# Which operand stands still in a recurrent fp32r product: weights or carry

### Which function is being tuned?

```python
# x: (4, 1024, 48, 48); W tap: (1024, 1024); b: (1024,)
fea = group_norm(x)                      # 32 channels a group, over the whole image
def step(carry, row):                    # carry, row: (4, 1024, 48)
    new = relu(einsum('oc,ncw->now', Wm, carry) + b) + row
    return new, new
_, ys  = scan(step, fea[row 0], fea[rows 1..47])          # downwards: 47 steps
_, ys2 = scan(step, down[47], down[0..46], reverse=True)  # upwards: 47 steps
out = x + concat(ys2, down[47:])
```

### Which lines change?

The operands change places. The carry, 128 channels x 128 columns, is now the stationary operand (`st_hi`, `st_lo`), and the matrix streams as 512 output channels at a time. The 192 columns of a row are cut into three chains of 64 columns. One stage takes two chain steps (two chains, or two that stand at different rows), so that 282 chain steps make 141 stages of 16 units; a unit is three matmuls of 512 columns. The new rows come out with columns on the partitions. VectorE adds bias and addend in pieces of 256 channels, TensorE transposes them (8 transposes of 128x128 a stage), ScalarE writes the high part and VectorE the low part of the next stationary operand. The input, the stored rows and the output lie in the new layout, the group norm's tables are per partition and group, and its statistics are taken from 1 KB pieces of rows instead of 1.5 KB. Four addend tiles (2 MB) are loaded ahead of the last statistics tile, and the first rows are loaded again behind the weights. All stages are unrolled instead of looped.

```diff
-WAVE = 5
...
+MEMBERS = ((0, 1), (2, 0), (1, 2))
+TAKEN = (0, 2, 1)
+HOMES = ((3, 1), (2, 0), (1, 2))
+SLOTS = 4
+UNITS = ((0, 0), (1, 0), (2, 0), (3, 0), (0, 1), (1, 1), (4, 0), (5, 0), (6, 0), (7, 0),
+         (2, 1), (3, 1), (4, 1), (5, 1), (6, 1), (7, 1))
+TURN_AFTER = {2: (1, 2), 4: (1, 3), 12: (0, 0), 14: (0, 1)}
...
+def steps_of(g):
+
+    lower, upper = MEMBERS[g % 3]
+    t = {(2 * g) % 3: 2 * g, (2 * g + 1) % 3: 2 * g + 1}
+    return ((lower, t[lower] // 3), (upper, t[upper] // 3))
...
+        st_hi = sb("st_hi", [P, K, SLOTS, Q], F32R)
+        st_lo = sb("st_lo", [P, K, SLOTS, Q], F32R)
+        area = [sb(f"area{a}", [P, TILE_PAIRS * C]) for a in range(2)]
+        a_ring = sb("a_ring", [P, A_OWN * C])
...
+        def turned(yt, m):
+            return bank[2 + (PIECES * yt + m // 2) % T_BANKS][:, (m % 2) * P:(m % 2 + 1) * P]
+
+        def turned_piece(yt, j, lo, hi):
+            b = bank[2 + (PIECES * yt + j) % T_BANKS]
+            return b[:, 0:PIECE].rearrange("p (m s c) -> p m s c", m=2, s=2)[:, :, lo:hi, :]
...
+        def stationary(st, g, k):
+            first = TAKEN[g % 3]
+            return st[:, k, first:first + 2, :].rearrange("p s c -> p (s c)")
...
+            for g in range(A_OWN):
+                load_addend(g)
...
+            def normalise(g):
+                pool.wait_ge(a_loaded[g % A_SLOTS], 32 * (g // A_SLOTS + 1))
+                parts = Q * sum(downs[g])
+                assert downs[g][0]
+                t = per_group(a_tile[g % A_SLOTS])[0:parts]
+                pool.tensor_tensor(t, t, table(gn_mean)[0:parts], ALU.subtract).then_inc(centred, 1)
+                pool.wait_ge(centred, g + 1)
+                pool.tensor_tensor(t, t, table(gn_rstd)[0:parts], ALU.mult).then_inc(xn_ready, 1)
...
+            def output(g):
+                n = outs.index(g)
+                pool.wait_ge(x_loaded[g % X_SLOTS], 32 * (n // X_SLOTS + 1))
+                pool.wait_ge(y_ready, y_count(g, PIECES - 1))
+                t = x_tile[g % X_SLOTS]
+                pool.tensor_tensor(t, t, y_tile[(g + 2) % Y_SLOTS], ALU.add).then_inc(out_ready, 1)
...
-            with act.Fori(0, STEPS) as s:
-                for m in range(K):
-                    act.wait_ge(psum_ready, K * s + m + 1)
-                    act.activation(act_part[:, m, :], bank[m][:, COLS:2 * COLS], ACT.Identity,
-                                   bias=bias_sb[:, m:m + 1]).then_inc(act_ready, 1)
...
+            def split_hi(yt, j):
+                act.wait_ge(t_ready, t_count(yt, j))
+                act.activation(home(st_hi, yt, j), turned_piece(yt, j, *halves(yt)), ACT.Copy).then_inc(hi_ready, 1)
+
+            for yt in range(G + 1):
+                for j in range(PIECES):
+                    split_hi(yt, j)
...
+            def split_lo(yt, j):
+                dve.wait_ge(hi_ready, t_count(yt, j))
+                dve.tensor_tensor(home(st_lo, yt, j), turned_piece(yt, j, *halves(yt)),
+                                  home(st_hi, yt, j).bitcast(F32), ALU.subtract).then_inc(lo_ready, 1)
...
-            def row_tiles(row, j, parity, addend, xn_before=None, last=False):
-
-                for m in range(K):
-                    n = K * (row - 1) + m
-                    dve.wait_ge(act_ready, n + 1)
-                    dve.tensor_tensor(summed[:, m % 2, :], bank[m][:, 0:COLS], act_part[:, m, :],
-                                      ALU.add).then_inc(sum_ready, 1)
-                    dve.wait_ge(sum_ready, n + 1)
-                    if xn_before is not None:
-                        dve.wait_ge(xn_ready, xn_before + m + 1)
-                    dve.scalar_tensor_tensor(out=tile(d_ring, j, m), in0=summed[:, m % 2, :], scalar=0.0,
-                                             in1=addend(m), op0=ALU.max, op1=ALU.add).then_inc(row_ready, 1)
-                    if not last:
-                        split(row, parity, j, m)
...
+            def add_row(g, j):
+                yt = g + 2
+                dve.tensor_tensor(summed[:, cols(j)], acc(j // 2)[:, (j % 2) * PIECE:(j % 2 + 1) * PIECE],
+                                  bias_sb[:, cols(j)], ALU.add).then_inc(sum_ready, 1)
+                if j == 0:
+                    if any(downs[g]):
+                        dve.wait_ge(xn_ready, g + 1)
+                    if not all(downs[g]):
+                        dve.wait_ge(a_loaded[g % A_SLOTS], 32 * (g // A_SLOTS + 1))
+                    if yt >= Y_SLOTS:
+                        dve.wait_ge(d_stored[yt % Y_SLOTS], d_count[yt - Y_SLOTS])
+                    if g - Y_SLOTS in outs:
+                        dve.wait_ge(out_ready, outs.index(g - Y_SLOTS) + 1)
+                dve.wait_ge(sum_ready, PIECES * g + j + 1)
+                dve.scalar_tensor_tensor(out=y_tile[yt % Y_SLOTS][:, cols(j)], in0=summed[:, cols(j)], scalar=0.0,
+                                         in1=a_tile[g % A_SLOTS][:, cols(j)], op0=ALU.max, op1=ALU.add
+                                         ).then_inc(y_ready, 1)
+
+            for g in range(G):
+                for o in range(2):
+                    dve.wait_ge(acc_ready, 2 * g + o + 1)
+                    for j in (2 * o, 2 * o + 1):
+                        add_row(g, j)
+                    if g < G - 1:
+                        for j in (2 * o, 2 * o + 1):
+                            split_lo(g + 2, j)
...
-            def product(parity, m, k):
-
-                out_cols = slice(m * P, (m + 1) * P)
-                pe.matmul(bank[m][:, 0:2 * COLS], w_hi[:, k, out_cols],
-                          carry[:, parity, k, :, :].rearrange("p s c -> p (s c)"), start=(k == 0), stop=False)
-                last = pe.matmul(bank[m][:, 0:COLS], w_lo[:, k, out_cols], carry[:, parity, k, 0, :],
-                                 start=False, stop=(k == K - 1))
-                if k == K - 1:
-                    last.then_inc(psum_ready, 1)
...
-            with pe.Fori(1, STEPS // 2) as pair:
-                for parity in range(2):
-                    done = K * (2 * pair + parity)
-
-
-                    pe.wait_ge(carry_ready, done + K - 2)
-                    for k in range(K - 2):
-                        product(parity, 0, k)
-                    pe.wait_ge(carry_ready, done + K - 1)
-                    product(parity, 0, K - 2)
-                    for k in range(K - 1):
-                        product(parity, 1, k)
-                    pe.wait_ge(carry_ready, done + K)
-                    product(parity, 0, K - 1)
-                    product(parity, 1, K - 1)
-                    for m in range(2, K):
-                        for k in range(K):
-                            product(parity, m, k)
...
+            def turn(yt, j):
+                for m in (2 * j, 2 * j + 1):
+                    final = pe.transpose(turned(yt, m), y_tile[yt % Y_SLOTS][:, m * P:(m + 1) * P], ident[:, :])
+                final.then_inc(t_ready, 1)
+
+            def unit(g, k, o):
+                final = k == K - 1
+                if k == 0 and g >= 1:
+                    pe.wait_ge(sum_ready, PIECES * (g - 1) + 2 * o + 2)
+                if o == 0:
+                    pe.wait_ge(hi_ready, t_count(g + 1 if g else 0, k // 2))
+                if g == 0 and o == 0:
+                    pe.wait_ge(w_hi_ready, k + 1)
+                out, span = acc(o)[:, :], slice(o * HALF, (o + 1) * HALF)
+                pe.matmul(out, stationary(st_hi, g, k), w_hi[:, k, span], start=(k == 0), stop=False)
+                if g == 0 and o == 0:
+                    if k < V_POOL:
+                        pe.wait_ge(w_lo_ready, k + 1)
+                    else:
+                        pe.wait_ge(w_lo_rest_ready, k - V_POOL + 1)
+                pe.matmul(out, stationary(st_hi, g, k), w_lo[:, k, span], start=False, stop=False)
+                if o == 0:
+                    pe.wait_ge(lo_ready, t_count(g + 1 if g else 0, k // 2))
+                last = pe.matmul(out, stationary(st_lo, g, k), w_hi[:, k, span], start=False, stop=final)
+                if final:
+                    last.then_inc(acc_ready, 1)
+
+            for j in range(PIECES):
+                pe.wait_ge(y_ready, j + 1)
+                turn(0, j)
+            for g in range(G):
+                for n, (k, o) in enumerate(UNITS):
+                    unit(g, k, o)
+                    if g == 0 and n in (6, 8):
+                        pe.wait_ge(p1_ready, 1)
+                        for j in ((0, 1), (2, 3))[n == 8]:
+                            turn(1, j)
+                    if n in TURN_AFTER:
+                        before, j = TURN_AFTER[n]
+                        of = g - before
+                        if 0 <= of < G - 1:
+                            pe.wait_ge(y_ready, y_count(of, j))
+                            turn(of + 2, j)
```

More of the change, by code:

```diff
@@ L26, with is_up, row_of, maker @@
 P = 128
-SLOTS = 8
+K = 8
+C = 1024
+H = 48
+NI = 4
+CHUNKS = 3
+Q = 64
+HALF = 512
+PIECE = 256
+PIECES = 4
 GN_GROUP = 32
+NG = C // GN_GROUP
```

(183 more changed lines are left out.)

320 lines of the change are left out of this document (107 added, 213 removed).

### What does the profiler show before the change?

The page is one execution under the profiler, slowest core; times in us unless marked ns, Lnnn a source line. Parts: engine busy times, 40 slices in busy tenths (PEclk is TensorE's granted clock), DMA queues, the critical chain, the costliest instruction groups (busy, mean ns, idle before and its releaser), DMA issues.

```text
span 1849.8 us, 33139 instructions
## 1 busy us (share of the span) xinstructions
PE 1717.3 (93%) x12036; PEld 1716.3 (93%) x12036; DVE 1196.8 (65%) x3282; ACT 316.9 (17%) x763; POOL 647.7 (35%) x1145
## 2 busy tenths in 40 slices
PE   0029999999999999999999999999999999999999
PEld 0029999999999999999999999999999999999999
DVE  7998666666666666666665566556565656566564
ACT  0011111111111111111111111111111111111111
POOL 0046454445444444445432222222222222222222
PEclk9999999999999999999999999999999999999999
DMA  9953222121212222220002242424333333424111
GB/s 351 368 188 120 95 76 102 68 103 68 102 68 103 76 94 87 84 98 22 0 0 77 110 153 102 153 102 154 115 140 124 132 136 120 148 107 153 51 51 51
DMA packets 61436, 206.07 MB, mean 111 GB/s; under 512 B 4160, under 2 KB 33856, under 8 KB 61376
## 3 DMA queue, kind: packets, MB, share of 16 engines
q1 hardware_dynamic: 61232, 205.54, 30.6%
q10 hardware_dynamic: 144, 0.00, 0.0%
HBM read 136.32 MB, written 69.21 MB: 111 GB/s over the span
## 4 chain that ended last, share of the span: by engine, by line
PE 91%; DMA 4%; DVE 4%; SPq 1%; issue 0%; ACT 0%; POOLq 0%; POOL 0%; DVEq 0%
PE bank L411 63%; PE bank L413 28%; DMA x_ring<-x_rows 2%; DMA d_ring<-x_rows 2%; DVE work L286 1%; SPq L142 1%; DVE d_ring L342 1%; DVE moments L297 0%; DVE carry L332 0%; DVE carry L334 0%; DVE w_lo L349 0%; DVE d_ring L365 0%; DVE summed L360 0%; DVE spread L311 0%; ACT work L273 0%
## 5 line engine op out<-in xcount | busy, mean ns | idle before, releaser
L411 PE MATMUL bank<-carry,w_hi 128*128 128x384 f32 x6016 | 1715.8, 360 | 13.1 <-DVE carry L334 10.0
L413 PE MATMUL bank<-carry,w_lo 128*128 128x192 f32 x6016 | 1507.7, 251 | 0.0
L413 PEld LDWEIGHTS bank<-carry,w_lo 128*128 128x128 f32 x6016 | 1151.2, 191 | 0.0
L411 PEld LDWEIGHTS bank<-carry,w_hi 128*128 128x128 f32 x6016 | 1131.2, 188 | 13.7 <-issue 10.0
L360 DVE TENSOR_TENSOR summed<-bank,work 128x192 f32<-128x192 f32 x752 | 266.6, 355 | 553.4 <-ACT work L273 530.7
L273 ACT ACTIVATE work<-bank,bias_sb 128x192 f32<-128x192 f32 x752 | 307.4, 421 | 1416.2 <-PE bank L413 1416.2
L243 POOL TENSOR_TENSOR x_ring<-x_ring,d_ring 128x192 f32<-128x192 f32 x384 | 229.4, 597 | 662.1 <-DVE carry L334 649.4
L334 DVE TENSOR_TENSOR carry<-d_ring,carry 128x192 fp32r<-128x192 f32 x752 | 337.4, 449 | 26.1
L223 POOL TENSOR_TENSOR xn<-x_ring,gn_mean 128x192 f32<-128x192 f32 x376 | 215.5, 573 | 395.3 <-DVE d_ring L365 386.2
L332 DVE CAST carry<-d_ring 128x192 fp32r<-128x192 f32 x752 | 197.0, 262 | 26.1
L226 POOL TENSOR_TENSOR xn<-xn,gn_rstd 128x192 f32<-128x192 f32 x376 | 191.9, 510 | 29.5
(11 more groups left out here) (24 smaller groups left out, 12.3 us busy)
## 6 DMA issues: line engine op xcount, KB each, us to landing
x_ring<-x_rows SPq DMA_DIRECT2D x88, 768.0 KB, 6.7
out_rows<-x_ring SPq DMA_DIRECT2D x47, 768.0 KB, 3.9
down_rows<-d_ring SPq DMA_DIRECT2D x40, 768.0 KB, 3.6
d_ring<-down_rows SPq DMA_DIRECT2D x40, 768.0 KB, 5.4
d_ring<-x_rows SPq DMA_DIRECT2D x12, 1536.0 KB, 16.2
x_ring<-x_rows SPq DMA_DIRECT2D x8, 1536.0 KB, 16.4
d_ring<-w_t SPq DMA_DIRECT2D x7, 512.0 KB, 9.0
out_rows<-x_ring SPq DMA_DIRECT2D x8, 96.0 KB, 1.6
```

The source lines that it names most:

```text
L411: pe.matmul(bank[m][:, 0:2 * COLS], w_hi[:, k, out_cols], carry[:, parity, k, :, :].rearrange("p s c -> p (s c)"), start=(k == 0), stop=False)
L413: last = pe.matmul(bank[m][:, 0:COLS], w_lo[:, k, out_cols], carry[:, parity, k, 0, :], start=False, stop=(k == K - 1))
```

### How fast was the old version?

| what | before |
|---|---|
| median of 3 runs, us | 1884.48 (1852.03 to 1885.66) |
| profiled execution, us; its span, us | 1851.62; 1849.8 |
| TensorE busy, us, and share of the span | 1717.3 (93%) |
| VectorE, ScalarE, GpSimd busy | 65%, 17%, 35% |
| granted TensorE clock, mean | 0.999 (of 2.4 GHz) |
| chain that ended last | TensorE 91%, DMA 4%, VectorE 4% |
| `w_lo` on GpSimd, 128x1024, mean of one, us | 2.345 |
| DMA, input for the statistics, 100 to 118 us | 347 GB/s |
| end: last matmul to end of the span, us | 1843.57 to 1849.8 |

### What was predicted before the run?

TensorE was taken to bound the kernel after the statistics: 140 stages at 11.5 us (1610), first product at 133, stage 0 some 18, end 8, sum 1769 us. Predicted 1765 us, 8 times in 10 between 1670 and 1850.

### What happened to the run time?

New time over old: 1.0247, so slower.

| what | before | after |
|---|---|---|
| median, us | 1852.36 (10 runs, 1851.82 to 1886.28) | 1897.64 (10 runs, 1891.8 to 1904.62) |
| ratio after / before, 95% interval | | 1.0247 (1.023 to 1.0265) |
| profiled execution, its span, us | 1851.62; 1849.8 | 1902.33; 1900.6 |
| TensorE busy, us | 1717.3 | 1699.9 |
| first wait of TensorE, for the statistics, us | 112.8 | 131.6 |

The kernel became 2.5% slower. Some executions of the kernel before take about 1885 us instead of 1852 (the first three happened to hold two of them); the ratio is taken against the others. In the trace of the kernel before the last matmul starts at 1845.58 us and ends at 1845.83; the 1843.57 us given for it ahead of the prediction was wrong.

A forecast was written before the change was run, and what follows sets the result against it.

The forecast's parts named there:

- the new rows would be ready in time: In each stage, add, relu and split take about 0.5 us each; each piece has 1.9 us or more before its transpose.
- The gap between matmuls: TensorE's stream: 44 ns per pair, 267 us in all, taken for weight loads; 512-column matmuls hide them, 0.217 us each.
- The transposes: Eight added to each TensorE stage; at an estimated 0.142 us each, half a pair, 1.1 us more a stage.
- The start: Before steady stages: 2 MB more, smaller pieces, reloaded rows; first product at about 133 us, stage 0 some 18 us.
- a way to a slower kernel: Every stage: fp32 transposes at 0.28 us, pieces 0.7 us late, 1.8 us more, about 2020 us; slower by over 2% 0.06.
- The end: The kernel's end after the stages needs about 8 us.

### Why was the prediction wrong?

The forecast was 1765 us, 1670 to 1850, faster. Measured were 1897.64 us, slower by 2.5%. Against its sum of 1769 us the profiled span of 1900.6 us is 131 over, and four of its terms make that up.

**The main cause: VectorE's add was held by GpSimd, +58 us.** The forecast said that the new rows would be ready in time, since add, relu and split were about 0.5 us each by the mean durations of the kernel before, and each piece had 1.9 us; it put the wait at nothing. Both figures were right for a piece that is not disturbed (the add takes 0.42 us, and all upward stages 11.88 us). What failed is the step from a mean duration to a promise. The change turned GpSimd's operations from 0.51 to 0.60 us into operations of about 2 us on 1024 elements, and an add of two SBUF operands that starts while one is running ends about 0.3 us behind it. The first piece has 0.86 us of slack. In 41 of the 70 downward stages its add was held for 1.7 to 2.2 us, and each of these took 13.1 to 13.4 us instead of 11.88, which is 56.6 of the 58.1 us lost there. With GpSimd's work moved behind the fourth piece and nothing else changed, the kernel took 1846.56 us (ratio to the kernel before 0.9965, 0.995 to 0.998), so that this alone makes a loss of 2.5% out of a kernel about level with the one before. With GpSimd placed 0.45 us ahead of the first add, 66 of the 70 downward stages took 12.9 us and the kernel 1915.96 us (one run); with GpSimd just behind it, so that only the second add was held in all stages but one, 1849.14 us (one run).

The trace of the kernel before had shown it, behind a mean. The operation that writes the low part of the carry there (L334, two SBUF operands), with the mean of 449 ns that the forecast had used, took 0.36 us in 388 of its 752 executions and about 0.54 in the other 364, all of them beside GpSimd's normalisation:

```profile
500.02 0.58 POOL L223 TENSOR_TENSOR xn<-x_ring,gn_mean 128x192 f32<-128x192 f32 x1 [1.11 <-DVE d_ring L365]
500.27 0.55 DVE L334 TENSOR_TENSOR carry<-d_ring,carry 128x192 fp32r<-128x192 f32 x1
```

It ends 0.2 us behind GpSimd's operation there. No run split GpSimd's operations again in the new kernel, so that what their length alone costs is not shown.

The Trainium skill, "SBUF — State Buffer", section "Who interferes with whom", says that a VectorE instruction with two SBUF inputs contends with a GpSimd instruction that reads SBUF. By that rule the add and the normalisation exclude each other and the sum, with one operand in PSUM, goes free, and the traces agree: 2.05 us for the add, 0.41 us for the sum in the same stage. The same page's "SBUF: two separate sides" says that whichever starts first keeps the ports for the whole instruction; the traces agree on who waits: when the add started 0.01 us ahead it kept its 0.43 us, and GpSimd's operation was stretched from 1.92 to 2.19 us, by 0.27 us and so by less than the whole add.

**The gap between matmuls, mis-sized.** The forecast held the 44 ns of each pair of matmuls that are not streaming for weight loads that a longer matmul would cover, and put 0.217 us on a matmul of 512 columns. Measured are 0.2267. With matmuls of 256 and 384 columns the gaps were 12 to 14 ns too, so that this part belongs to each matmul whatever its width; of the old pair's 44 ns two such gaps make some 27, and the other 17 are put down to the load beside the short matmul (behind one of 192 columns a 512-column matmul took about 0.03 us longer; beside 384 columns this was not measured by itself). 6016 pairs had 267 us of gaps, 6768 matmuls have 6768 x 0.0134 = 91 us. The gain is 177 us, and not the 242 us that 0.217 gives.

The Trainium skill, "TensorE: Matmul & The Clock Gate", section "Wait — 56ns, not 53.3ns?", gives 215.7 ns from start to start for 512 columns at 2.4 GHz. The trace of this fp32r kernel, with a new weight load at each matmul, differs with 227 ns, and the measurement decides.

**The transposes, nearly right.** The forecast was 0.142 us each. Without them a stage took 10.88 us instead of 11.88, which makes 0.125 each and 141 us in all. They take back four fifths of the 177 us; what is left of the whole idea is 36 us. With the gap term, a stage has 11.88 us instead of the 11.5 forecast, 53 us in 140 stages; 7 of these are a rounding, as the forecast's own 48 x 0.217 and 8 x 0.142 make 11.55.

**The start, +20 us.** The forecast put the first product at 133 us and 18 us on the first stage. Measured are 157.6 us and 13.7 (171.31 less 157.61). The statistics end at 131.6 us instead of 112.8, because 2 MB of addends come ahead of them and 1 KB pieces arrive at 348 GB/s where 1.5 KB pieces had 373: with 2 KB pieces and the addends behind the weights they ended at 115.3 us and the kernel took 1870.33 us. The two were not run apart. By these rates an estimate gives 6 us to the 2 MB and 7 us to the smaller pieces (37.7 MB of input), and the other 5 or 6 of the 18.8 us stay open. Between the statistics and the first product lie 5.1 us of waiting for the first row, loaded behind the weights, and four pieces normalised in 15.2 us, three of them at 4.1 us each, again with VectorE held by GpSimd. The forecast named the extra bytes and the reload, and allowed too little for all of it.

58 + 53 + 20 us are the 131 us, to within a microsecond. The end was forecast as 8 us and took 8.3. The forecast had named a way to a slower kernel: transposes of 0.28 us each and pieces 0.7 us late in each stage. The transposes cost 0.125 us; the pieces did come late, by 0.83 us a stage on average, but in the downward half alone and from a cause that the forecast did not name.

### What carries over to other kernels?

Before widening GpSimd's elementwise operations, list VectorE's instructions with two SBUF operands and their slack: each can be held for a whole GpSimd operation, and one with 0.86 us of slack cost 1.2 to 1.5 us a stage here when it was held by an operation of 2 us. A mean duration hides this; look whether the instruction has two durations, and what runs beside the longer one. A wait that puts GpSimd's work where VectorE has no such instruction cost nothing and brought 51 us here. And a saving in gaps between matmuls is to be charged with the gap that each matmul keeps, and with every transpose that the new layout wants.

### What did the runs show of the hardware?

- A VectorE instruction with two SBUF operands that starts while a GpSimd operation runs ends 0.28 to 0.39 us behind it (115 of 116 adds of the kernel after) or 0.2 us behind it (the writing of the low part in the kernel before); one with an operand in PSUM keeps its 0.41 to 0.43 us (78 sums).
- The fixed gap: fp32r matmuls of 256, 384 and 512 columns start every 0.119, 0.172 and 0.227 us at the full granted clock, 12 to 14 ns over their columns.
- A pair of 128 x 128 fp32 transposes between such matmuls costs 0.25 us, although the record of each shows 0.27 to 0.28 us.
- The first six matmuls of the kernel after start 0.42 to 0.57 us apart, half speed or less, and the next ones 0.23; ahead of them TensorE had been all but idle for 26 us. 512 columns at the lower level of the clock, 1.2 GHz, are 0.427 us. The trace's record of the granted clock begins only at 160.36 us, with 1.00, just where the intervals shorten, so that the 1.00 which the profile prints for the time before stands for no record. It is 1.3 us in all.
